# First graph layer of a four-layer network: 8 of 104 edge groups kept on chip and summed by TensorE, instead of being sent to DRAM by accumulating scatters

## The chip, the cores and the metric

The kernel runs on one core of a Trainium2 chip. The metric is the device time of one execution in microseconds (us), as the median of several runs. TensorE (PE), VectorE (DVE), ScalarE (ACT), GpSimd (POOL) and SyncE (SP) run side by side and meet at semaphores.

## What is computed

A graph has N = 3125 nodes with 128 features, and 53125 edges (50000 drawn ones and one loop for each node), sorted by `dst`. Four layers follow each other, each as x = layernorm(x + layer(x)). Only the first, layer 0, is touched by the change:

```python
support = x @ W
msgs = support[col] * vals[:, None]               # col = dst (sorted), vals = edge_weight
out = jax.ops.segment_sum(msgs, row, num_segments=N)   # row = src (in no order)
x = _layernorm(x + out + b)
```

So every edge reads the row of a node of a sorted list, scales it, and adds it to the row of a node in no order. The product with W is linear and is taken after the sum. Layer 1 is an attention layer with a feed-forward part, layer 2 holds two graph-attention steps with a softmax over edges, layer 3 is another attention layer.

## The kernel before

The edges are padded to 416 tiles of 128 edges (one edge for each partition), in 104 groups of G = 4 tiles. In layer 0 (the functions `send` of each engine) a group g passes these stations:

- SP: `fetch_sources` (L467) brings the group's 512 source numbers, the same on every partition; `fetch_window` (L451) brings for each tile the window of 128 consecutive rows of x in which its sorted `dst` lie.
- DVE: `make_hot` (L912) compares an iota with the edge's place in the window, for a 0/1 matrix; PE transposes it (L1309), ACT copies it out of PSUM (L651), and PE multiplies it with the window (`spread`, L1319), which gives each edge its row of x.
- ACT scales the rows by the edge weights into `msg` (L770). DVE finds (L928) which edges of one tile have the same source; PE sums these into one row with a matmul (`merge`, L1349, the tiles `psA<-msg,score`); ACT copies the merged rows to `rowbuf` (`copy_merged`, L781).
- DVE works out where each row goes (L936, L941: the first edge of a source gets the source's row, the others a spare row), and POOL sends each tile with one indirect DMA that adds into a DRAM table (`send`, L575). There are G = 4 tables `agg_table`, one for each k, so that two DMAs to the same table are a group apart; before sending to a table POOL waits until its last one has landed.

The order is made by these waits: `rows` has SLOTS = 4 places, so DVE (before L941) and ACT (before L781) wait until the scatter of four groups earlier has landed, and the other engines run at most some three groups ahead of POOL. PE works one group ahead in its first half: transposes and spread of g+1, then merge of g. Most engines run the groups as 4 written out, a loop over the middle ones, and 4 written out at the end. SP calls `load_rest` after the first four groups: a store, ten small loads, the whole of x (L434, L436) and 32 weights (L438). DVE calls `masks` (L888 to L907) before the last four groups, for the later layers.

At the very start SP issues the four DMAs that clear the tables (L419), from zeros in `nodebuf`. When all scatters have landed, SP loads the four tables back in 7 chunks (CHUNKS: six of 4 blocks of 128 nodes, one of 1 block), PE adds the four (`sum_tables`, L1363), ACT copies the sum, PE multiplies with W0 (L1369) and adds the bias as a matmul of one row (`add_row`, L1479), and DVE takes x + z and its statistics for the layer norm (L1166, L1126), block by block.

Of the kernel before, what the change touches and what calls it, by code (L numbers as in the profile page):

```python
# [42 lines left out]
LAG = SPAN + 4  # L43
STAGED = 3
# [7 lines left out]
def gnn_program(nc, a, out):  # L52
    ctx = ExitStack()
    with ctx:
# [77 lines left out]
        row_b0 = sb("row_b0", [1, D])  # L132
# [51 lines left out]
        prod = [sb(f"prod{i}", [P, G, D]) for i in range(2)]  # L184
        leaky = [sb(f"leaky{i}", [P, G, D]) for i in range(2)]
# [22 lines left out]
        s_wts = sem("weights_landed")  # L208
        s_pool = sem("pool_made")
# [110 lines left out]
        def col(name):  # L320
# [3 lines left out]
            (W0[:, :], a["L0_gnn_W"]),  # L324
# [4 lines left out]
            (row_b0[:, :], row("L0_gnn_b")),  # L329
# [17 lines left out]
        def per_group(names):  # L347
# [9 lines left out]
        SEND = {**SPREAD, **per_group("hot_ready spread_used matched place_ready within_ready off_ready "  # L357
                                      "merged merged_copied"),
                "rows_sent": [16 * NG] * G, "sources_landed": [16 * TURNS] * SLOTS}
# [4 lines left out]
        def per_chunk(names):  # L364
# [4 lines left out]
        n_ag, = shared("ag", [per_chunk("summed copied")])  # L369
        n_tr = shared("tr", [per_chunk("in_psum copied")] * 3)  # L370
        n_tr[2:2] = shared("fed_tr", [per_chunk("in_psum copied")])
        n_ff, = shared("ff", [{**LN, **per_chunk("gained fed_ready up_ready up_copied scaled v_ready stats3_ready var3_ready "
                                                 "std3_ready rstd3_ready coef3_ready")}])
# [37 lines left out]
        def _(sp):  # L411
# [5 lines left out]
            sp.wait_ge(s_pool, 1)  # L417
            for k in range(G):
                sp.dma_start(agg_table[k].rearrange("(p r) f -> p (r f)", p=P), zeros).then_inc(s_clear[k], 16)  # L419

            def load_rest():

                sp.wait_ge(s_cols, 1)
                sp.dma_start(rel_table.rearrange(by_rows, q=QUARTERS, r=ROWS), rel_rows).then_inc(s_rel, 16)
                for j, at in enumerate((0, 1, P, P + 1)):
                    sp.dma_start(ends_i[:, j, :],
                                 a["dst"][at:at + P * (TILES - 1) + 1:P].rearrange("(o t) -> o t", o=1)).then_inc(s_edges, 16)
                sp.wait_ge(s_rel, 16)
                sp.wait_ge(s_colsv, 1)
                for n, at in enumerate((1, 0, 2)):  # L430
                    for h in range(GHEADS):
                        sp.dma_start(near_dst[h * ST:(h + 1) * ST, n],
                                     a["dst"][at:at + EPAD].rearrange("(c j p) -> j c p", c=NSPAN, j=ST)).then_inc(s_edges, 16)
                sp.dma_start(xN[:, 0:FULLB, :], a["x"][0:FULLB * P, :].rearrange("(b p) f -> p b f", p=P)).then_inc(s_x, 16)  # L434
                sp.wait_ge(s_pool, 2)
                sp.dma_start(xN[0:TAILR, FULLB, :], a["x"][FULLB * P:N, :]).then_inc(s_x, 16)  # L436
                for dst, src in weight_loads:
                    sp.dma_start(dst, src).then_inc(s_wts, 16)  # L438
# [24 lines left out]
            def fetch_sources(i, s):  # L463

                g = SLOTS * i + s
                reached(sp, a_send.matched, g - SLOTS + 1)
                sp.dma_start(sources[s], a["src"][bass.ds(g * (G * P), G * P)].rearrange("(o e) -> o e", o=1)  # L467
                             .to_broadcast([P, G * P])).then_inc(a_send.sources_landed[s].sem, 16)
                fetch_window(a_send, a["x"], i, s)
            turns(sp, fetch_sources, load_rest)  # L470
            for k in range(G):
                sp.wait_ge(a_send.rows_sent[k].sem, a_send.rows_sent[k].base + 16 * NG)
# [56 lines left out]
        def _(pool):  # L529
# [36 lines left out]
            def send(i, s):  # L566

                ns, g = a_send, SLOTS * i + s
                pool.wait_ge(ns.place_ready.sem, ns.place_ready.base + g + 1)
                pool.wait_ge(ns.merged_copied.sem, ns.merged_copied.base + g + 1)  # L570
                for k in range(G):
                    if isinstance(i, int) and g == 0:
                        pool.wait_ge(s_clear[k], 16)
                    reached(pool, ns.rows_sent[k], 16 * g)
# [3 lines left out]
            for g in range(NG):  # L578
                send(*divmod(g, SLOTS))
# [50 lines left out]
        def _(act):  # L630
# [132 lines left out]
            def send(i, s):  # L763

                ns, g, par = a_send, SLOTS * i + s, s % 2
                next_hotT(ns, i, s)
                act.wait_ge(ns.spread_ready.sem, ns.spread_ready.base + g + 1)
                reached(act, ns.merged, g - 1)
                for k in range(G):
                    last = nc.scalar.activation(msg[par][:, k, :], psQ[par][:, k * D:(k + 1) * D], ACT.Copy,  # L770
                                                scale=weight[:, bass.ds(G * g + k, 1)])
                last.then_inc(ns.spread_used.sem, 1)
                if behind(i, s):
                    copy_merged(*behind(i, s))

            def copy_merged(i, s):
                ns, g, par = a_send, SLOTS * i + s, s % 2
                act.wait_ge(ns.merged.sem, ns.merged.base + g + 1)
                for k in range(G):
                    reached(act, ns.rows_sent[k], 16 * (g - SLOTS + 1))  # L780
                nc.scalar.copy(rows[s][:, 0:G * D], psA[par][:, 0:G * D]).then_inc(ns.merged_copied.sem, 1)  # L781
# [7 lines left out]

# [848 lines left out]
```

## Time and profile before

| | |
|---|---|
| median of 3 runs | 3474.82 us |
| lowest and highest | 3463.53 and 3485.34 us |
| the profiled execution | 3469.68 us |
| its span, first to last instruction | 3467.9 us |
| instructions | 60775 |
| mean granted TensorE clock | 0.811 of full speed |
| layer 0's scatters, first and last start | 34.20 and 838.64 us |
| what follows in layer 0, until the first gather of layer 1 | about 839 to 935 us |

The page of a profile gives each engine's busy time, the chain of work that ended last, and the groups of instructions; the trace can be asked for the instructions of a stretch in order of time, for the waits, and for one line's durations. An instruction's line (L575) is a line of the kernel below. "issue" as a releaser means that the engine waited for nothing that the profile shows. A float32 matmul appears as two instructions (x8 for four products).

### The profile page before, as it was taken

To read this page: it belongs to the slowest core of one execution; us is meant where nothing else is said; L and a number is where in the kernel's file an instruction comes from. 1 tells how busy PE (TensorE), PEld (TensorE's weight loads), DVE (VectorE), ACT (ScalarE), POOL (GpSimd) and SP (SyncE) were. 2 spreads that over 40 slices of the span, in tenths; PEclk is the share of its full clock that TensorE was granted. 3 is DMA by queue.
4 is the path that set the end of the run, shared out by engine and by line. 5 is a ranking of instruction groups with operands and counts; after the bars stand their busy time and mean duration, and the time that the engine had idled before them with its cause. 6 is when DMAs were issued, how large, how long until landed. Compare 5 with 4: busy or idle time off the path is not lost.

```text
span 3467.9 us, 60775 instructions
## 1 busy us (share of the span) xinstructions
PE 2320.0 (67%) x14138; PEld 2013.0 (58%) x14138; DVE 1948.8 (56%) x5784; ACT 1668.5 (48%) x3880; POOL 2327.4 (67%) x2123
## 2 busy tenths in 40 slices
PE   3666666653777777764677777567777756777776
PEld 3555555552566666653566666356666645666665
DVE  2222222222366666763577777447777765776676
ACT  2322222221365555633456665446665644665564
POOL 4888888885277777712777776177777705777773
PEclk8655555556899999987889888678888978999998
DMA  8666666665255555504666564365665505555552
GB/s 226 112 101 107 101 107 102 107 102 100 91 152 153 151 154 153 149 3 107 152 156 160 152 156 117 75 162 150 152 161 150 147 12 160 156 157 154 153 157 77
DMA packets 556721, 450.27 MB, mean 130 GB/s; under 512 B 106599, under 2 KB 475410, under 8 KB 556050
## 3 DMA queue, kind: packets, MB, share of 16 engines
q1 hardware_dynamic: 430098, 256.66, 27.4%
q0 software_dynamic: 126464, 191.83, 27.2%
q8 instruction: 59, 0.97, 0.1%
q14 instruction: 100, 0.82, 0.1%
HBM read 395.37 MB, written 52.38 MB: 129 GB/s over the span
## 4 chain that ended last, share of the span: by engine, by line
POOL 49%; issue 22%; PE 11%; DVE 7%; DMA 6%; SPq 2%; ACT 2%; DVEq 1%; POOLq 0%; ACTq 0%
POOL agg_table L575 16%; POOL rowbuf L562 16%; POOL nodebuf L598 12%; POOL rowbuf L598 5%; DMA rowbuf<-kv_table,idx 2%; PE psQ L1522 2%; PE psA L1397 2%; PE psA L1401 2%; DMA nodebuf<-xs_table,src_idx 1%; PE psQ L1409 1%; DVE nodebuf L1028 1%; DVE nodebuf L920 1%; SPq L451 1%; PE psA L1363 1%; DVE stats L1126 1%
## 5 line engine op out<-in xcount | busy, mean ns | idle before, releaser
L562 POOL DMA_INDIRECT rowbuf<-kv_table,idx x832 | 815.1, 980 | 317.8 <-issue 238.7
L598 POOL DMA_INDIRECT nodebuf<-xs_table,src_idx x608 | 598.5, 984 | 348.0 <-issue 179.8
L575 POOL DMA_INDIRECT agg_table<-rowbuf,place x416 | 661.4, 1590 | 172.2 <-issue 121.6
L1319 PE MATMUL psQ<-winbuf,hotT 128*128 128x128 f32 x2496 | 417.6, 319 | 299.9 <-ACT hotT L651 246.0
L651 ACT COPY hotT<-psT 128x512 f32<-128x512 f32 x312 | 182.6, 585 | 835.1 <-PE psT L1309 823.7
L1319 PEld LDWEIGHTS psQ<-winbuf,hotT 128*128 128x128 f32 x2496 | 359.7, 222 | 381.4 <-issue 323.4
L635 ACT ACTIVATE hot<-iota,dst_rel 128x128 f32<-128x128 f32 x1664 | 525.3, 386 | 9.3 <-PE psQ L1409 9.3
L1337 PE MATMUL psA<-hot,msg 128*128 128x128 f32 x1664 | 355.0, 296 | 131.7 <-DVE msg L973 128.0
L920 DVE TENSOR_TENSOR nodebuf<-nodebuf,psA 128x256 f32 x832 | 348.9, 419 | 57.1 <-DVE nodebuf L920 6.2
L1337 PEld LDWEIGHTS psA<-hot,msg 128*128 128x128 f32 x1664 | 263.0, 199 | 170.5 <-DVE nodebuf L920 122.1
L1349 PE MATMUL psA<-msg,score 128*128 128x128 f32 x832 | 203.3, 422 | 207.2 <-issue 146.2
L1397 PE MATMUL psA<-nodebuf,ident 128*128 128x260 f32 x608 | 221.4, 499 | 171.5 <-DMA nodebuf<-xs_table,src_idx 168.5
L1339 PE MATMUL psA<-hot,score 128*128 128x128 f32 x1664 | 335.8, 285 | 0.0
L1349 PEld LDWEIGHTS psA<-msg,score 128*128 128x128 f32 x832 | 176.3, 313 | 230.0 <-issue 228.0
L642 ACT ACTIVATE hot<-hot,ones 128x512 f32<-128x512 f32 x416 | 297.5, 715 | 7.6
L941 DVE TENSOR_TENSOR place<-off,src_f 128x4 int32<-128x4 f32 x104 | 17.3, 167 | 504.2 <-DMA agg_table<-rowbuf,place 503.1
L1401 PEld LDWEIGHTS psA<-winbuf,hotT 128*128 128x128 f32 x1664 | 283.0, 240 | 22.3
L951 DVE TENSOR_TENSOR prod<-rowbuf,psQ 128x512 f32<-128x512 f32 x208 | 143.1, 688 | 260.7 <-DMA rowbuf<-kv_table,idx 259.9
L1401 PE MATMUL psA<-winbuf,hotT 128*128 128x130 f32 x1664 | 277.0, 321 | 0.0
L1028 DVE TENSOR_TENSOR nodebuf<-nodebuf,psQ 128x128 f32 x832 | 235.2, 283 | 64.2 <-PE psQ L1409 18.0
L1409 PE MATMUL psQ<-hot,msg 128*128 128x128 f32 x1664 | 258.2, 304 | 13.9 <-DVE msg L1011 9.5
L1339 PEld LDWEIGHTS psA<-hot,score 128*128 128x128 f32 x1664 | 266.1, 201 | 0.0
(229 smaller groups left out, 3974.8 us busy)
## 6 DMA issues: line engine op xcount, KB each, us to landing
winbuf<-xd_table SPq DMA_DIRECT2D x832, 65.0 KB
winbuf<-q_table SPq DMA_DIRECT2D x832, 64.0 KB
nodebuf<-in_src SPq DMA_DIRECT2D x104, 256.0 KB, 3.6
winbuf<-in_x SPq DMA_DIRECT2D x416, 64.0 KB
prod<-rel_table SPq DMA_DIRECT2D x104, 256.0 KB
score<-rel_table SPq DMA_DIRECT2D x104, 256.0 KB, 3.7
rowbuf<-kv_table,idx POOLq DMA_INDIRECT x832
nodebuf<-xs_table,src_idx POOLq DMA_INDIRECT x608
```

Of the source, the lines that this page charges most:

```text
L562: pool.indirect_dma_start(out=rows[s][:, k * width:(k + 1) * width], out_offset=None, in_=table, in_offset=bass.IndirectOffsetOnAxis(ap=id ...
L575: pool.indirect_dma_start(out=agg_table[k], out_offset=bass.IndirectOffsetOnAxis(ap=place[s][:, k:k + 1], axis=0), in_=rows[s][:, k * D:(k ...
L598: pool.indirect_dma_start(out=slot[:, k, :], out_offset=None, in_=xs_table[n][:, :], in_offset=bass.IndirectOffsetOnAxis(ap=src_idx[:, G * ...
L635: last = nc.scalar.activation(hot[s][:, k, :], iota[:, :], ACT.Square, bias=rel(i, s, k), scale=-1.0)
L642: nc.scalar.activation(flat, flat, ACT.Relu, bias=ones[:, 0:1], scale=-1.0).then_inc(ns.hot_ready.sem, 1)
L920: V.tensor_tensor(d, d, psS[s % 2][:, k], ALU.add).then_inc(ns.acc_written.sem, 1)
L1319: last = mm(psQ[par][:, k * D:(k + 1) * D], hotT[par][:, k, :], window[s][:, k, :], start=True, stop=True)
L1337: last = mm(psS[par][:, k, 0, :], messages(s, k), hot[s][:, k, :], start=True, stop=True)
L1339: last = mm(psS[par][:, k, 1, :], weights(par, k), hot[s][:, k, :], start=True, stop=True)
L1349: last = mm(psA[par][:, k * D:(k + 1) * D], matched[par][:, k, :], msg[par][:, k, :], start=True, stop=True)
L1401: last = mm(psZ[par][:, k, 0:GW], hotT[par][:, k, :], wide_window[s][:, k, :], start=False, stop=k % 2 == 1)
L1409: last = mm(psQ[m % 2][:, k * P:(k + 1) * P], msg[m % 2][:, k, :], hot[m % SLOTS][:, k, :], start=True, stop=True)
```

## The change

Eight groups (g = 2, 5, ..., 23, `DENSE`) are not sent. ACT writes their scaled rows, unmerged, to `dense_rows` in `nodebuf` (`keep_rows`). From group 24 on, these 32 tiles are summed into all 25 blocks of nodes. For a tile and a chunk of 512 nodes DVE makes a matrix of 0 and 1 by comparing `wide_iota` with the edge's source less the chunk's first node (`make_spots`, one `tensor_scalar` of 128x512), and PE multiplies the tile's rows with it, accumulating over the 32 tiles in PSUM (`sum_spots`). This is cut into 100 batches (two tiles of width 512, or eight tiles of width 128 for the last chunk), spread by `DUE` over the groups 24 to 97. After a chunk's last batch ACT copies the sum (`copy_dense`), PE multiplies it with W0 (`project_dense`) and DVE adds it to x (`add_dense`). The bias is added to x by one DVE instruction (`add_first_bias`), and the matmuls of `add_row` go.

Besides: the layer's loops are written out for all engines; the clearing DMAs are issued by ACT; SP's `load_rest` is cut into 11 parts, one after every fourth group; x comes in three parts; W0 and the bias have a semaphore of their own.

```diff
+LEAD = 11
+DENSE = tuple(range(2, 24, 3))
+SENT = tuple(g for g in range(NG) if g not in DENSE)
+DTILES = len(DENSE) * G
+SPOTS = 3
+ROOM = 1024
+WIDTHS = [nb * P for _, nb in CHUNKS]
+BATCHES = [(c, t, ROOM // WIDTHS[c]) for c in range(len(CHUNKS)) for t in range(0, DTILES, ROOM // WIDTHS[c])]
+FROM, UNTIL = DENSE[-1] + 1, NG - 6
+DUE = [FROM + n * (UNTIL - FROM) // len(BATCHES) for n in range(len(BATCHES))]
...
+        spots = [prodbuf[:, :], leakybuf[:, :], nodebuf[:, 6144:6144 + ROOM]]
+        dense_T = [rowspace[:, i * 4 * P:(i + 1) * 4 * P] for i in range(2)]
+        wide_iota = nodebuf[:, 6144 + ROOM:6144 + ROOM + 4 * P]
...
-            sp.wait_ge(s_pool, 1)
-            for k in range(G):
-                sp.dma_start(agg_table[k].rearrange("(p r) f -> p (r f)", p=P), zeros).then_inc(s_clear[k], 16)
...
+            for g in range(NG):
+                if g in SENT:
+                    fetch_sources(SENT.index(g))
+                fetch_window(a_send, a["x"], *divmod(g, SLOTS))
+                if g % SLOTS == SLOTS - 1 and g // SLOTS < LEAD:
+                    load_rest(g // SLOTS)
...
@@ block.scalar
+            def keep_rows(g):
+                ns, d = a_send, DENSE.index(g)
+                act.wait_ge(ns.spread_ready.sem, ns.spread_ready.base + g + 1)
...
+                for k in range(G):
+                    last = nc.scalar.activation(dense_rows[d][:, k, :], psQ[g % 2][:, k * D:(k + 1) * D], ACT.Copy,
+                                                scale=weight[:, G * g + k:G * g + k + 1])
+                last.then_inc(ns.spread_used.sem, 1)
...
+            def copy_dense(c):
+                reached(act, dense.summed, sum(1 for batch in BATCHES if batch[0] <= c))
+                reached(act, dense_z.z_ready, c - 1)
+                nc.scalar.copy(dense_T[c % 2][:, 0:WIDTHS[c]], up_psum[c % 2][:, 0:WIDTHS[c]]).then_inc(dense.copied.sem, 1)
...
+            act.wait_ge(s_pool, 1)
+            for k in range(G):
+                act.dma_start(agg_table[k].rearrange("(p r) f -> p (r f)", p=P), zeros).then_inc(s_clear[k], 16)
...
@@ block.vector
+            def make_spots(n):
+                c, t, count = BATCHES[n]
+                width, room = WIDTHS[c], spots[n % SPOTS]
+                reached(dve, dense.summed, n - SPOTS + 1)
+                for j in range(count):
+                    last = V.tensor_scalar(room[:, j * width:(j + 1) * width], wide_iota[:, 0:width], src_near[:, c, t + j:t + j + 1],
+                                           None, ALU.is_equal)
+                last.then_inc(s_spots, 1)
+
+            def add_first_bias():
...
+                link(V.tensor_tensor(xN[:, :, :], xN[:, :, :], bc_b0[:, :].unsqueeze(1).to_broadcast([P, NB, D]), ALU.add))
...
-            turns(dve, send, late=masks)
+            for g in range(NG):
+                if g in SENT:
+                    match(g)
+                next_hot(g)
+                if g in SENT:
+                    find_places(g)
...
+                for n in range(len(BATCHES)):
+                    if DUE[n] == g:
+                        make_spots(n)
...
+                if g == SLOTS * (TURNS - 1) - 1:
+                    masks()
...
@@ block.tensor
+            def sum_spots(n):
+                c, t, count = BATCHES[n]
+                width, room = WIDTHS[c], spots[n % SPOTS]
+                pe.wait_ge(s_spots, n + 1)
...
+                for j in range(count):
+                    d, k = divmod(t + j, G)
+                    last = mm(up_psum[c % 2][:, 0:width], dense_rows[d][:, k, :], room[:, j * width:(j + 1) * width],
+                              start=t + j == 0, stop=t + j == DTILES - 1)
+                last.then_inc(dense.summed.sem, 1)
...
             def project_sums(z, b):
                 c, j = divmod(b, 4)
-                mm(z, agg_T[c % 2][:, j, :], W0[:, :], start=True, stop=False)
-                return add_row(z, row_b0[0:1, :])
+                return mm(z, agg_T[c % 2][:, j, :], W0[:, :], start=True, stop=True)
...
+                if g in SENT:
+                    merge(g)
+                for n in range(len(BATCHES)):
+                    if DUE[n] == g - 1:
+                        sum_spots(n)
+                if g - 3 in FILLED:
+                    project_dense(FILLED.index(g - 3))
```

## Rows read from the trace of the kernel before

**Rows 1.** The page: the chain that ended last, by engine, and L575's group over the whole span.
```profile
POOL 49%; issue 22%; PE 11%; DVE 7%; DMA 6%; SPq 2%; ACT 2%; DVEq 1%; POOLq 0%; ACTq 0%
L575 POOL DMA_INDIRECT agg_table<-rowbuf,place x416 | 661.4, 1590 | 172.2 <-issue 121.6 <-ACT rowbuf L781 44.1 <-DMA agg_table<-rowbuf,place 6.4
```
**Rows 2.** The waits from 100 to 770 us: who waited for whom, us, times, longest.
```profile
DVE place L941 <- DMA agg_table<-rowbuf,place: 467.4, 88, 5.7
...
POOL agg_table L575 <- issue: 105.5, 346, 0.3
```
**Rows 3.** The line L575 from 100 to 770 us: durations in ns, min/median/max.
```profile
L575 POOL DMA_INDIRECT agg_table<-rowbuf,place x356: 1552/1553/2032, 99.2 to 768.8; - x178
```
**Rows 4.** SP and POOL in order of time, 27 to 82 us: start, us, instruction.
```profile
36.65 7.36 SPq L436 DMA_DIRECT2D xN<-in_x  x1
60.73 0.34 SPq L467 DMA_DIRECT2D nodebuf<-in_src  x1
...
57.04 1.55 POOL L575 DMA_INDIRECT agg_table<-rowbuf,place  x1 [0.30 <-issue]
74.82 1.55 POOL L575 DMA_INDIRECT agg_table<-rowbuf,place  x1 [16.23 <-ACT rowbuf L781]
```
**Rows 5.** The start: POOL's first scatter, and the line L419 with its landings (min/median/max).
```profile
34.20 1.77 POOL L575 DMA_INDIRECT agg_table<-rowbuf,place  x1 [27.60 <-ACT rowbuf L781]
...
L419 SPq DMA_DIRECT2D agg_table<-nodebuf x4: 372/712/1223, 3.7 to 5.6; - x4
...
DMA to landing us min/median/max: 6.2/11.6/16.7
```
**Rows 6.** One scatter of POOL and the DVE instruction beside it, 92 to 104 us.
```profile
101.04 1.97 POOL L575 DMA_INDIRECT agg_table<-rowbuf,place  x1 [0.30 <-issue]
...
100.90 0.69 DVE L912 TENSOR_TENSOR hot<-iota,dst_rel 128x512 f32<-128x512 f32 x1
```
**Rows 7.** POOL and then DVE in order of time during `masks`, 776 to 798 us.
```profile
778.04 3.18 POOL L575 DMA_INDIRECT agg_table<-rowbuf,place  x1 [0.30 <-issue]
781.52 1.55 POOL L575 DMA_INDIRECT agg_table<-rowbuf,place  x1 [0.30 <-issue]
...
777.90 1.88 DVE L888 TENSOR_TENSOR touch_fwd<-nodebuf 64x1664 bf16<-64x1664 int32 x1
...
781.62 0.58 DVE L891 TENSOR_SCALAR far_fwd<-touch_fwd 64x1664 bf16<-64x1664 bf16 x1
...
782.31 0.66 DVE L893 TENSOR_SCALAR apart_fwd<-same_fwd 64x1664 bf16<-64x1664 bf16 x1
```
**Rows 8.** DVE's lines L870 and L912: durations in ns, min/median/max.
```profile
L870 DVE TENSOR_SCALAR to_spare<-src_f,spare_f x1: 427/427/427, 12.8 to 12.8; 128x416 f32<-128x416 f32 x1
L912 DVE TENSOR_TENSOR hot<-iota,dst_rel x104: 677/686/724, 13.9 to 797.9; 128x512 f32<-128x512 f32 x104
```
**Rows 9.** PE's groups of instructions by shape, 100 to 770 us: count, busy us, mean ns, idle before.
```profile
L1349 PE MATMUL psA<-msg,score 128*128 128x128 f32 x712 | 182.7, 438 | 182.0 <-issue 122.4 <-DVE score L928 59.6
L1319 PE MATMUL psQ<-winbuf,hotT 128*128 128x128 f32 x712 | 160.1, 396 | 70.0 <-ACT hotT L651 70.0
L1309 PE MATMUL psT<-ident,hot 128*128 128x128 f32 x356 | 94.4, 421 | 0.0
```
**Rows 10.** Four passes 512 columns wide (two products), in layer 1, twice.
```profile
1512.69 1.98 PE L1578 MATMUL psA<-nodebuf,W 128*128 128x512 f32 x4 [1.20 <-ACT nodebuf L802]
1533.65 3.43 PE L1578 MATMUL psA<-nodebuf,W 128*128 128x512 f32 x4 [7.13 <-ACT winbuf L810]
```
**Rows 11.** Stretches: us, busy of PE, PEld, DVE, ACT, POOL (count), granted clock, DMA share, GB/s.
```profile
400.00:500.00 100.00, 61.56 (x265) 53.32 (x263) 27.46 (x151) 29.35 (x79) 83.86 (x54) 0.57 0.63 103
...
1200.00:1300.00 100.00, 74.17 (x543) 66.23 (x542) 70.32 (x158) 58.98 (x135) 76.22 (x79) 0.96 0.56 152
```
**Rows 12.** POOL's last scatter, and one bias product in the chain that ended last.
```profile
838.64 1.55 POOL L575 DMA_INDIRECT agg_table<-rowbuf,place  x1 [0.30 <-issue]
...
901.84 0.43 PE psA L1479 x2
```

## What is predicted, before the run

> **What bounds the kernel now.** The page's chain of work is read first: POOL leads it, and the scatters of L575 cost 661.4 us of POOL in all [rows 1]. They fill layer 0 from 34.20 us [rows 5] to 838.64 us [rows 12], so the reader looks at that stretch alone. In its middle, 100 to 770 us, the waits say who is late: DVE stood 467.4 us before L941 until a scatter had landed, while POOL's own idle time is "issue", at most 0.3 us before each scatter [rows 2]. So POOL never lacked rows, and everything else follows it. A scatter takes 1.55 us in the median [rows 3] and 0.30 us of issue lies before it [rows 2, 4], together 1.86 us, or 7.43 us for a group. TensorE is 62% busy there, but at a granted clock of 0.57, which is mostly its lower level of 1.2 GHz [rows 11].
>
> Two more things are to be seen. POOL stood still once, 16.23 us before the scatter at 74.82 us, because SP had no time for windows: after the fourth group it worked through its loads and took up the groups again at 60.73 us; the load of x alone held its queue for 7.36 us [rows 4]. And the scatters' mean is 1590 ns where the median is 1553 [rows 1, 3]: 416 x 0.037 = 15.4 us are stretches. Where they come from is seen in one: a scatter that starts at 101.04 us, inside a DVE comparison of two SBUF tensors that ends at 101.59, takes 1.97 us, 0.42 more [rows 6]. During `masks` one that starts inside a comparison of 1.88 us takes 3.18 us [rows 7].
>
> **What the change removes.** 8 x 4 = 32 scatters go: 32 x 1.86 = -59.4 us, as long as POOL stays the bound. SP's loads come in parts between groups, so the stop goes: 74.82 - (57.04 + 1.86) = -15.9 us. It could come back in part where SP issues a third of x, but rows for three groups lie ready then, so I keep between -10 and -16. The start: ACT now issues the clears, and SP's first windows don't queue behind them. POOL can't start before the last clear has landed, at latest 5.6 + 16.7 = 22.3 us, against 34.20 now [rows 5]: between 0 and -12 us. The rows must still pass five stations, and the engines of the DMA are the same, so I take -4.
>
> After the scatters, 25 pairs of bias passes go from PE, 0.43 us each, and they lie in the chain [rows 12]: 25 x 0.43 = -10.8. Some of it may turn into waits for ScalarE and DVE; I take -9, with 0 as the other end.
>
> **What it adds to DVE.** 96 batches have two comparisons of 128x512, 4 have eight of 128x128. The nearest row is L870, a `tensor_scalar` with the same operands at 416 columns: 0.43 us. A two-tensor operation of 512 columns takes 0.69 [rows 8]. So between 0.43 and 0.69 each, and I take 0.5: 192 x 0.5 + 32 x 0.2 = 102 us, over the 74 groups from 24 to 97, which POOL makes 550 us long. DVE is busy for 27 of 100 us there [rows 11], so 0.27 x 550 + 102 = 251 us of 550 fit. What is queued behind them on DVE is the next group's match; PE waits for it, but both are groups ahead of POOL, so it costs nothing while the cover of some three groups, 22 us, stands.
>
> They do cost through POOL. A scatter that starts inside a DVE operation which holds it waits for that operation's end [rows 6, 7]. If the comparisons hold POOL the same way, DVE is in one for 102 / 550 = 19% of the time, and a scatter that hits one loses half of it: 74 x 4 x 0.19 x 0.25 = 14 us. They can also line up, since DVE wakes at a landing: then each of 74 groups loses a whole comparison, and once more in the shifted `make_hot`, (0.5 + 0.4) x 74 = 67 us less what is lost today. They can also cost nothing, if a comparison with one tensor doesn't hold POOL. And of the 15.4 us, some part goes with the loops. I take +10, and 0 to +40 as ends. The seven additions of `add_dense` and the bias on all of x (128x3200; by L912's 0.69 us for 512, some 4.3 us) hold two or three scatters: +2.
>
> **What it adds to PE.** Per group now: (182.7 + 160.1 + 94.4) / 89 = 4.9 us busy, and 70.0 / 89 = 0.8 us of waiting for the copied transposes [rows 9]. A batch of two tiles is four passes of 512 columns: 3.43 us at the lower level, 1.98 at the upper, as layer 1 shows both [rows 10]. With 96 / 74 = 1.3 batches a group: 4.9 + 0.8 + 4.5 = 10.2 us a group if the clock stays low, above POOL's 7.43; at full clock 4.9 x 0.57 = 2.8 (an estimate that scales the work with the granted clock) + 0.8 + 2.6 = 6.2 us, below it. So this hangs on the clock. The trace has a stretch that is like it: 74 of 100 us busy, granted 0.96 [rows 11]. In layer 0 PE idles in long pieces in each group, and is throttled; the sums fill these pieces. I take the upper level, so PE is no bound and costs nothing.
>
> The Trainium skill (TensorE: Matmul & The Clock Gate, "HAM oscillation — how this bites in real kernels") says that pauses between bursts bring the lower clock back. The rows agree: 62% busy in pieces with 0.57 granted, 74% with 0.96. By that rule alone the sum would not change.
>
> ACT has 7 copies more, and the other parts (places, projections) are hidden likewise; of the written-out loops I expect no cost: the loops' branches go, and layer 2 is written out already.
>
> **The sum.** -59.4 - 15.9 - 4 - 9 + 10 + 2 = -76.3 us. The profiled execution's time was 3469.7 us, so 3393 us; it was 5.1 us below the median of the runs, and against 3474.8 the forecast is 3398 us. Nothing after layer 0 changes.
>
> **The rivals.**
> 1. *PE becomes the bound* (the other sign). If the clock stays as it is in layer 0, a group takes 10.2 us instead of 7.43 over 74 groups: +205 us, so 3398 + 205 = 3603 us. It is slower than before as soon as a group takes more than 7.43 + 77 / 74 = 8.5 us. For it speaks the clock of 0.57 at 62% busy. Against it: at 10.2 us a group PE would be without pauses, and such a PE isn't throttled in layer 1. 5 in 100.
> 2. *Every comparison holds POOL for its whole length.* POOL is in a scatter 1.55 of 1.86 us, so 0.83 x 102 = 85 us instead of 10: 3473 us, no change. Against it: at 781.52 us a scatter of 1.55 us ran beside two `tensor_scalar` of 0.58 and 0.66 us, and was not stretched at all, where one that starts in a two-tensor operation was [rows 7]. Those were bf16 on 64 partitions, which leaves some room. 7 in 100.
>    The Trainium skill (SBUF — State Buffer, "SBUF: two separate sides" and "Who interferes with whom") speaks for this rival: a `tensor_scalar` in a two-port mode locks GpSimd out, and descriptors of its DMAs can't be written meanwhile. The measured scatter at 781.52 us doesn't show it.
> 3. *The early groups can't feed POOL.* From group 0 to 23 POOL sends 16 of 24 groups, so the others must make a group in 16 x 7.43 / 24 = 4.95 us. PE needs now 4.9 + 0.8 less a third of the merges, 182.7 / 89 / 3 = 0.7: 5.0 us at the low clock. If a group takes 6 us there, 24 x 1.05 = 25 us of the gain is lost: 3423 us. For it speaks that SP has its loads in between. 12 in 100.
> 4. *The scatters and comparisons line up:* +30 more, 3428 us. 8 in 100.
>
> **How the numbers follow.** The forecast has 68 in 100: 3398 us. Its own range goes from the best bounds (-59.4 - 16 - 12 - 10.8 + 2: 3379) to +40 in the port and 0 after the scatters (3437). Rivals 3 and 4 lie inside; rivals 1 and 2, 12 in 100, lie outside. For the spread of the runs, 0.3% each way, I take 3372 to 3445 us. About 1%, 35 us, is what a measurement of this kernel can tell from no change; so faster by over 1% is under 3440: 0.68 + 0.12 + 0.08 less 0.02 at the edge = 0.86. Within 1%: rival 2 and that edge, 0.09. Slower: 0.05.
>
> **What would show it.** POOL's last scatter should start near 838.6 - 67 = 771 us, the first near 30, no gap of over 5 us between; 384 scatters with a median of 1553 ns and a mean near 1.60 us; a granted clock of 0.9 or more from about 250 to 760 us and PE some 70% busy; the comparisons at 0.43 to 0.5 us; from the last scatter to layer 1's first gather some 9 us less than now. POOL waiting for the copied rows (L781) from 250 us on would show rival 1; before 170 us, rival 3. A median of scatters well above 1.6 us shows rival 2. The forecast is wrong first of all if POOL's pace isn't kept when DVE and PE are twice as busy.

## The result, and the profile after

The changed kernel takes 3388.5 us in the median of 4 runs (3383.9 to 3392.8), against 3472.9 us for the kernel before, measured beside it. The ratio is 0.9755 with a 95% interval of 0.9719 to 0.9791. That is 84 us less, where 77 had been forecast (3398 us).

The page of the changed kernel: the chain that ended last by engine, then the group of the scatters (line, engine, operation, count | busy us, mean ns | idle before, releaser).

```profile
POOL 46%; issue 22%; PE 14%; DVE 7%; DMA 7%; ACT 2%; SPq 1%; DVEq 0%; POOLq 0%; ACTq 0%
L610 POOL DMA_INDIRECT agg_table<-rowbuf,place x384 | 619.1, 1612 | 146.2 <-issue 107.3 <-ACT rowbuf L824 29.4 <-DMA agg_table<-rowbuf,place 9.6
```

POOL still leads the chain, with 384 scatters instead of 416. Their mean has risen from 1590 to 1612 ns [rows 1]. The waits of the changed kernel from 100 to 770 us (who waited for whom: us, times, longest):

```profile
DVE place L1010 <- DMA agg_table<-rowbuf,place: 364.5, 82, 9.1
...
POOL agg_table L610 <- issue: 98.2, 322, 0.3
```

This is the picture of [rows 2]: DVE waits for landings, 364 us instead of 467, and POOL for nothing but its own issue. Its first and its last scatter, and the first gather of layer 1, in order of time:

```profile
35.07 1.77 POOL L610 DMA_INDIRECT agg_table<-rowbuf,place  x1 [28.47 <-ACT rowbuf L824]
...
770.38 1.55 POOL L610 DMA_INDIRECT agg_table<-rowbuf,place  x1 [0.30 <-issue]
...
851.05 3.19 POOL L597 DMA_INDIRECT rowbuf<-kv_table,idx  x1 [19.43 <-DMA idx<-src_idx]
```

Before, these stood at 34.20 [rows 5], 838.64 [rows 12] and 935.37 us. So 68.3 us are won until the last scatter, and 16.1 us between it and layer 1 (80.67 us instead of 96.73). From there to the end the profiled execution before took 2532.5 us and the one after 2539.8. Nothing is changed there, and the eleven variants below have 2528 to 2543 us, so this is how far one execution stands from another. With these 7.3 us the sum is -77.1 us, the difference of the two profiled spans (3467.9 and 3390.8 us). The medians differ by 84 us, which is what the first two terms give.

TensorE's clock came out as forecast. Stretches of the changed kernel (us; busy of PE, PEld, DVE, ACT, POOL; granted clock, DMA share, GB/s):

```profile
200.00:300.00 100.00, 71.88 (x332) 47.03 (x332) 41.80 (x168) 25.84 (x74) 83.85 (x51) 0.91 0.62 110
...
400.00:500.00 100.00, 74.82 (x347) 48.92 (x345) 42.76 (x185) 29.28 (x83) 83.86 (x54) 0.91 0.64 104
```

In [rows 11] the second of these had 61.56 us of PE at 0.57. Now it has 74.82 us at 0.91. POOL's 83.86 us are the same to the hundredth: its pace was kept although DVE went from 27 to 43 us and PE had a third more instructions. The level lasts as long as the sums do, whose last comparison starts at 698.3 us: from 700 to 760 us the granted clock is 0.69.

### The profile page after: what moved, and what is told of

Its sections match the earlier page's. It is cut to its first block, busy times and chain, and to the rows that moved or that the text cites. A ratio compares the mean times of both kernels' runs of the same rounds, so it can differ in the third digit from the quotient of the medians.

```text
span 3390.8 us, 59501 instructions
## 1 busy us (share of the span) xinstructions
PE 2352.0 (69%) x14522; PEld 1963.2 (58%) x14522; DVE 2030.2 (60%) x5947; ACT 1659.9 (49%) x3879; POOL 2294.6 (68%) x2091
## 4 chain that ended last, share of the span: by engine, by line
POOL 46%; issue 22%; PE 14%; DVE 7%; DMA 7%; ACT 2%; SPq 1%; DVEq 0%; POOLq 0%; ACTq 0%
POOL rowbuf L597 16%; POOL nodebuf L633 14%; POOL agg_table L610 11%; POOL rowbuf L633 4%; PE psA L1479 2%; PE psQ L1653 2%; DMA rowbuf<-kv_table,idx 2%; DMA agg_table<-rowbuf,place 2%; DMA nodebuf<-xs_table,src_idx 2%; PE psA L1531 1%; PE psA L1535 1%; PE psA L1467 1%; PE psQ L1543 1%; PE psQ L1436 1%; DVE nodebuf L981 1%
## 5 line engine op out<-in xcount | busy, mean ns | idle before, releaser
L597 POOL DMA_INDIRECT rowbuf<-kv_table,idx x832 | 826.1, 993 | 317.5 <-issue 243.9
L610 POOL DMA_INDIRECT agg_table<-rowbuf,place x384 | 619.1, 1612 | 146.2 <-issue 107.3
L1436 PE MATMUL psQ<-winbuf,hotT 128*128 128x128 f32 x2496 | 363.5, 290 | 269.6 <-ACT hotT L686 245.0
L1436 PEld LDWEIGHTS psQ<-winbuf,hotT 128*128 128x128 f32 x2496 | 311.8, 196 | 337.2 <-issue 307.7
L1049 DVE TENSOR_TENSOR prodbuf<-rowbuf,psQ 128x512 f32<-128x512 f32 x208 | 143.0, 688 | 270.5 <-DMA rowbuf<-kv_table,idx 268.8
L1535 PEld LDWEIGHTS psA<-winbuf,hotT 128*128 128x128 f32 x1664 | 285.5, 241 | 22.7
L1089 DVE SCALAR_TENSOR_TENSOR leakybuf<-psA,att 128x512 f32<-128x512 f32 x208 | 143.3, 689 | 210.6 <-PE psA L1535 194.1
L633 POOL DMA_INDIRECT rowbuf<-xs_table,src_idx x224 | 219.9, 982 | 68.3 <-issue 66.1
```

Source lines behind the costliest of these rows:

```text
L597: pool.indirect_dma_start(out=rows[s][:, k * width:(k + 1) * width], out_offset=None, in_=table, in_offset=bass.IndirectOffsetOnAxis(ap=id ...
L610: pool.indirect_dma_start(out=agg_table[k], out_offset=bass.IndirectOffsetOnAxis(ap=place[s][:, k:k + 1], axis=0), in_=rows[s][:, k * D:(k ...
L633: pool.indirect_dma_start(out=slot[:, k, :], out_offset=None, in_=xs_table[n][:, :], in_offset=bass.IndirectOffsetOnAxis(ap=src_idx[:, G * ...
L1436: last = mm(psQ[par][:, k * D:(k + 1) * D], hotT[par][:, k, :], window[s][:, k, :], start=True, stop=True)
L1535: last = mm(psZ[par][:, k, 0:GW], hotT[par][:, k, :], wide_window[s][:, k, :], start=False, stop=k % 2 == 1)
```

## The experiments

All variants are edits of the changed kernel, and each was timed in three rounds beside the kernel before. "Last scatter" is the start of POOL's last scatter, 770.4 us in the changed kernel.

### What the kept groups are worth alone

```diff
-DENSE = tuple(range(2, 24, 3))
+DENSE = ()
-DUE = [FROM + n * (UNTIL - FROM) // len(BATCHES) for n in range(len(BATCHES))]
+BATCHES, DUE, FILLED = [], [], []
```

(the waits on them are taken out too)

> The changed kernel with no group kept on chip: all 104 are sent, the comparisons, their products and the additions of their sums are gone; the written-out loops, the spread loads, the bias in VectorE and the clears issued by ScalarE stay. Theory (GpSimd's scatters are the bound, at 1.86 us each): 32 scatters come back, 59.4 us, less the 6.7 us by which the changed kernel's scatters are stretched more than before, so about +54 us on the changed kernel: 3442 us, some 31 us less than before (15.9 of the stop at 59 us, 16 after the last scatter). The granted clock of layer 0 falls back to 0.5 to 0.6. Rival (the products kept on chip cost something that doesn't show in the scatters): the difference to the changed kernel is well below 50 us.

Measured: 3444.7 us, ratio to before 0.9915 (0.9891 to 0.9939). That is 56 us above the changed kernel, where 54 were expected. Its last scatter starts at 822.0 us, 51.7 us later than the changed kernel's, and the two spans differ by 51.8: the 59.4 us of the scatters, less 9.5 us by which the kept groups' kernel stretches its scatters more (22.7 us in all against 13.2), plus some 2 us of gaps, 3.3 of them one late landing at 286.5 us in this variant. Its row of the page, and the stretch of 400 us in the middle:

```profile
L605 POOL DMA_INDIRECT agg_table<-rowbuf,place x416 | 659.2, 1585 | 157.8 <-issue 123.7
```
```profile
300.00:700.00 400.00, 250.86 (x1063) 218.47 (x1064) 107.73 (x584) 118.69 (x323) 335.32 (x213) 0.56 0.63 107
```

The same stretch of the changed kernel:

```profile
300.00:700.00 400.00, 298.36 (x1396) 201.39 (x1396) 171.78 (x752) 113.05 (x318) 336.00 (x211) 0.89 0.63 104
```

So about two thirds of the gain, 52 to 56 of 84 us, is the 32 scatters, and 28 to 33 us come from the rest of the change (by the traces 16.6 until the last scatter and 16.2 behind it). The first of the busy times, PE's, shows the trade: with 333 instructions more PE is busy only 47.5 us longer, while the granted clock goes from 0.56 to 0.89. DVE, the third, has 64 us more. The kept groups paid for a good part of their matmuls by filling PE's pauses. That the kept groups' work did it, and not the written-out loops, is shown by the 0.56: this variant has those loops too.

### SyncE's loads in one piece

```diff
-                if g % SLOTS == SLOTS - 1 and g // SLOTS < LEAD:
-                    load_rest(g // SLOTS)
+                if g == SLOTS - 1:
+                    for turn in range(LEAD):
+                        load_rest(turn)
```

> The changed kernel with SyncE's other loads all issued after the fourth group, as before the change. Theory: the stop of GpSimd at about 59 us comes back, 16 us, all of it, since rows for three groups are ready at most: +14 to +18 us on the changed kernel. Rival (the dense groups 2 and 5 would hide part, since GpSimd is sent only two groups of three): the stop starts later or earlier by a group but SyncE's queue is as long; then +8 to +12 us.

Measured: 3415.0 us, 26.5 us above the changed kernel, more than expected. POOL in order of time:

```profile
50.93 1.55 POOL L611 DMA_INDIRECT agg_table<-rowbuf,place  x1 [0.31 <-DMA agg_table<-rowbuf,place]
75.69 1.55 POOL L611 DMA_INDIRECT agg_table<-rowbuf,place  x1 [23.20 <-issue]
```

The stop is back, and it is 23.20 us instead of 16.23 [rows 4]. Before, POOL sent the twelve scatters of three groups and then stopped, from 58.6 us on. Here group 2 is one of the kept ones, so POOL had only the eight scatters of two groups, and the stop begins one group earlier. It ends at the same time, 75 us. The last scatter starts at 793.6 us, 23.2 later, and the spans differ by 23.0; the rest of the 26.5 is spread of the runs. Spreading the loads is thus worth 16 us against the kernel before, as forecast (`none_kept` spreads them and has no stop), and 23 us once groups are kept. The rival, that the kept group hides part of the stop, had the sign wrong.

### The bias as a product

```diff
-                link(V.tensor_tensor(xN[:, :, :], xN[:, :, :], bc_b0[:, :].unsqueeze(1).to_broadcast([P, NB, D]), ALU.add))
...
-                return mm(z, agg_T[c % 2][:, j, :], W0[:, :], start=True, stop=True)
+                mm(z, agg_T[c % 2][:, j, :], W0[:, :], start=True, stop=False)
+                return mm(z, ones[0:1, :], bc_b0[0:1, :], start=False, stop=True)
```

> The changed kernel with the bias added again by a product of one row (1x128 weights) behind each product with W0, instead of by VectorE. In the traces the stretch from the last scatter to the first gather of layer 1 is 96.7 us before and 80.7 us after, 16.0 us less, where I had counted 25 pairs of bias passes at 0.43 us, 10.8 us. Theory A: the pair of bias passes costs 0.43 us and also slows the pair with W0 beside it (0.42 us before, some 0.22 after), so the stretch gets 15 us longer. Theory B: the other 5 us came from elsewhere (TensorE's clock at the start of the stretch, DMA landing earlier); then it gets 10 to 11 us longer.

The second variant has, in place of the last line, a product over all 128 partitions:

```diff
+                return mm(z, ident[:, :], bc_b0[:, :], start=False, stop=True)
```

> As bias_by_row, but the bias comes from a full product: the identity as weights and the bias on all 128 partitions. The same number of passes. Theory A1 (what is slow is changing between weights of one row and weights of 128 rows): a pass takes some 0.12 us, as in the sums of the tables, and 50 passes cost 6 us or less in the stretch from the last scatter to layer 1. Theory A2 (what is slow is alternating products of two kinds, or two products in one accumulation): it is as slow as bias_by_row, +15 us.

Measured, one row: 3398.8 us, and the stretch from the last scatter to layer 1 is 97.0 us, 16.3 more than the changed kernel's. Measured, full product: 3389.1 us, and the stretch is 84.6 us, 4.0 more. PE in order of time, the variant with one row:

```profile
786.16 0.49 PE L1503 MATMUL psA<-W,prodbuf 128*128 128x128 f32 x2
786.58 0.48 PE L1504 MATMUL psA<-bc_b,ones 1*128 1x128 f32 x2
786.99 0.49 PE L1503 MATMUL psA<-W,prodbuf 128*128 128x128 f32 x2
```

The variant with the full product:

```profile
786.14 0.39 PE L1504 MATMUL psA<-bc_b,ident 128*128 128x128 f32 x2
786.37 0.39 PE L1503 MATMUL psA<-W,prodbuf 128*128 128x128 f32 x2
786.59 0.39 PE L1504 MATMUL psA<-bc_b,ident 128*128 128x128 f32 x2
```

And the changed kernel, where only the products with W0 are left:

```profile
789.24 1.06 PE L1504 MATMUL psA<-W,prodbuf 128*128 128x128 f32 x8
790.13 3.74 PE L1498 MATMUL psA<-ident,nodebuf 128*128 128x128 f32 x32
```

Read the start times, not the durations. With one row, a pair starts every 0.42 us, the pairs with W0 too. With full products a pair starts every 0.22 us, and without the bias four pairs take 790.13 - 789.24 = 0.89 us, the same 0.22 each. The granted clock is 1.00 in all three stretches. So theory A holds, and A2 falls: it isn't the number of passes, nor two products in one accumulation, but the one-row product between two full ones, and the product beside it pays as well. Whether the change of the weights' rows does it, as A1 says, or the one row of the operand that streams past them, or whether one-row products in a row would be slow as well, isn't separated: in both variants weights and moving rows have the same count, and no run has several one-row products of 128 columns behind each other. Per block the bias cost 0.42 + 0.20 = 0.62 us, and 25 blocks 15.5 us of the measured 16.1.

Both variants also lose the long DVE instruction that adds the bias to all of x. It was not free either. The changed kernel:

```profile
247.38 4.29 POOL L610 DMA_INDIRECT agg_table<-rowbuf,place  x1 [0.30 <-issue]
...
246.75 3.48 DVE L1033 TENSOR_TENSOR xN<-xN,bc_b 128x3200 f32<-128x3200 f32 x1
```

A scatter that starts in it is held nearly to its end, 2.7 us. Without it the last scatter starts at 766.0 us (one row) and 767.2 us (full product), though 2.1 of the first one's 4.4 us are an earlier first scatter. The full product, 4.0 us, and this instruction, some 3 us, cost about the same, and the two kernels are equal in their medians.

### Does a comparison hold a scatter, and for how long?

```diff
+                    more = V.tensor_scalar(again, wide_iota[:, 0:width], src_near[:, c, t + j:t + j + 1], None, ALU.is_equal)
                     last = V.tensor_scalar(room[:, j * width:(j + 1) * width], wide_iota[:, 0:width], src_near[:, c, t + j:t + j + 1],
                                            None, ALU.is_equal)
```

> The changed kernel with each comparison of the 0/1 matrices made a second time, into memory that nobody reads. In the changed kernel's trace the scatters are stretched by 22 us in all (384 x (1612 - 1553) ns), some 6 us of it where a comparison was running as the scatter started. Theory (a scatter is held only if a VectorE operation of this kind is running at its start, and until that operation's end): 104 us more of comparisons give 5 to 15 us more of stretches: 3394 to 3404 us. Rival 2 of the prediction (the scatter is held for the comparisons' whole length): 0.83 x 104 = 86 us more: 3475 us. Third (VectorE is late with the matrices and TensorE with the sums): the waits would show it; it isn't expected at 60% busy.

```diff
-                    last = V.tensor_scalar(room[:, j * width:(j + 1) * width], wide_iota[:, 0:width], src_near[:, c, t + j:t + j + 1],
-                                           None, ALU.is_equal)
+                    last = V.tensor_tensor(room[:, j * width:(j + 1) * width], wide_iota[:, 0:width],
+                                           src_near[:, c, t + j:t + j + 1].to_broadcast([P, width]), ALU.is_equal)
```

> The changed kernel with each comparison as a tensor_tensor of two SBUF tensors (the source number broadcast along the row) instead of a tensor_scalar. It should last 0.69 us instead of the 0.53 us measured, and hold a scatter that starts in it, as the 0/1 matrices of the groups do. Theory: the hold depends on the length only, 0.69 / 0.53 squared = 1.7 times the 6 us that comparisons cost now: 3 to 10 us more, 3391 to 3399 us. Rival (a tensor_scalar with one tensor holds less than a tensor_tensor): 15 to 30 us more.

Measured: 3396.5 us with the comparisons twice, 8 more, and 3399.0 us with two tensors, 10.5 more. These differences are about as large as the spread of each kernel's four runs (9 to 13 us), so the traces have to say what they consist of. The mean scatter is 1626 and 1635 ns instead of 1612, so the stretches of all scatters are 5.5 and 9 us longer, and the last scatter starts at 776.2 and 777.3 us. Rival 2 would have made 86 us of the first, far outside any spread. Setting the two engines' instructions beside each other in order of time: in the changed kernel 33 of the 384 scatters start inside a comparison and are stretched by 6.2 us together; 31 start inside `make_hot`, 6.7 us; 41 inside a match, 2.7 us. With twice the comparisons it is 81 and 15.1 us, with two tensors about 60 and 15 us. So a `tensor_scalar` with one tensor does hold a scatter that starts in it, as a `tensor_tensor` does, and not beyond its own end. Of the changed kernel's 22.7 us of stretches only 0.6 us, in four scatters, have no DVE operation running at the start. In the doubled variant the comparisons cost 8.9 us more and the other operations 3.4 us less, since all of them stand elsewhere against POOL.

The scatters and the comparisons in the changed kernel, a group of two batches:

```profile
307.29 1.55 POOL L610 DMA_INDIRECT agg_table<-rowbuf,place  x1 [0.30 <-issue]
309.14 1.73 POOL L610 DMA_INDIRECT agg_table<-rowbuf,place  x1 [0.30 <-issue]
...
307.92 0.65 DVE L1026 TENSOR_SCALAR prodbuf<-nodebuf,src_near 128x512 f32<-128x512 f32 x1
...
308.98 0.47 DVE L1026 TENSOR_SCALAR leakybuf<-nodebuf,src_near 128x512 f32<-128x512 f32 x1
```

The comparison at 308.98 us is running when the scatter of 309.14 starts: the scatter is 0.18 us longer. The one at 307.92 us starts in the middle of the scatter before; that scatter is not longer, but the comparison is, 0.65 us instead of 0.47.

### TensorE with more than its share

```diff
-                    last = mm(up_psum[c % 2][:, 0:width], dense_rows[d][:, k, :], room[:, j * width:(j + 1) * width],
-                              start=t + j == 0, stop=t + j == DTILES - 1)
+                    for again in range(2):
+                        last = mm(up_psum[c % 2][:, 0:width], dense_rows[d][:, k, :], room[:, j * width:(j + 1) * width],
+                                  start=t + j + again == 0, stop=t + j + again == DTILES)
```

> The changed kernel with each product of kept rows and 0/1 matrix made and added twice (the kept edges count double in the result, so its output isn't the reference's). TensorE is busy 298 of 400 us in the changed kernel, 5.5 us a group, at a granted clock of 0.89. Another 1.3 x 1.98 = 2.6 us a group makes 8.1, and 0.8 us of waiting for the copied transposes: 8.9 us, above GpSimd's 7.43. Theory: TensorE becomes the bound, its clock is granted in full, and a group takes 8.0 to 8.9 us over 74 groups: 40 to 110 us more, 3430 to 3500 us, and GpSimd waits for the copied rows. Rival (the waits are filled, and GpSimd still sets the pace): less than 10 us more.

Measured: 3403.4 us, 15 more, between the theory's 40 to 110 and the rival's 10. The last scatter starts at 781.4 us, 11.0 later. The stretch in the middle, the waits there, and a gap of POOL:

```profile
300.00:700.00 400.00, 361.07 (x1569) 219.91 (x1569) 164.58 (x696) 107.72 (x307) 329.06 (x205) 1.00 0.60 100
```
```profile
DVE leakybuf L1026 <- PE psA L1480: 64.0, 19, 5.9
```
```profile
647.97 1.55 POOL L610 DMA_INDIRECT agg_table<-rowbuf,place  x1 [1.97 <-issue]
```

TensorE is the bound here: it is busy 90% of the time at a granted clock of 1.00, DVE waits for it before it can make the next matrices, and POOL has twelve gaps of 0.6 to 2 us, which make 10 us. The first of them is at 487 us.

The theory was too high in three ways. A group takes PE 8.0 us and not 8.9 (ACT's copies of the transposed matrices, one for each group, have this distance from group 24 to group 97). The 5.5 us that PE is busy in the changed kernel were taken as work, although part of it ran at the lower level, and four passes cost 1.72 us instead of 1.98 when they follow each other closely:

```profile
641.07 3.60 PE L1480 MATMUL psA<-leakybuf,nodebuf 128*128 128x512 f32 x8
644.50 0.60 PE L1426 MATMUL psT<-ident,hot 128*128 128x128 f32 x4
```

(eight passes in 644.50 - 641.07 = 3.43 us). Second, POOL's own group takes 7.6 us there with its stretches, and not 7.43: the difference is 0.4 us a group, some 27 us over 74 groups. Third, PE was ahead. From its transposes to the same group's first scatter it is 31 us at group 40 and 20 us at group 64, where it stays: 11 us of lead were used up before POOL had to wait. So the mechanism was right, and its size was not.

### Ten groups kept

```diff
-DENSE = tuple(range(2, 24, 3))
+DENSE = tuple(range(2, 32, 3))
```

> The changed kernel with ten groups kept (2, 5, ..., 29) instead of eight; the two more lie in memory that layer 0 no longer needs. 120 wide batches over 68 groups are 1.76 a group instead of 1.30. Theory: TensorE has 5.5 + 0.46 x 1.98 = 6.4 us a group, still below 7.43, so eight scatters less are 8 x 1.86 = 14.9 us less: 3372 to 3377 us. Rival (TensorE with its 0.8 us of waiting, 7.2 us a group, and jitter, falls behind GpSimd in places): 0 to 10 us less.

Measured: 3384.6 us, ratio to before 0.9744 (0.9727 to 0.9760), only 4 us below the changed kernel. The last scatter starts at 761.3 us, 9.1 earlier instead of 14.9. PE is no bound (322 of 400 us busy at 0.94), and POOL's gaps are those of the changed kernel, 1.8 us in all instead of 1.1. What is missing shows in the page:

```profile
L611 POOL DMA_INDIRECT agg_table<-rowbuf,place x376 | 613.0, 1630 | 143.3 <-issue 105.1
```

376 scatters at 1630 ns instead of 384 at 1612: the stretches grew from 22.7 to 29.0 us, 6 us of the 15. Comparisons cost 10.1 us instead of 6.3 and `make_hot` 11.0 instead of 6.7, so both are hit more often than a quarter more comparisons would explain. The other 5 us between 9.1 and 4 aren't in layer 0's scatters; the spread of the runs, 9 to 10 us for each kernel, is larger than that.

### The clears at the start

```diff
@@ block.sync
+            sp.wait_ge(s_pool, 1)
+            for k in range(G):
+                sp.dma_start(agg_table[k].rearrange("(p r) f -> p (r f)", p=P), zeros).then_inc(s_clear[k], 16)
```

> The changed kernel with the four clearing DMAs issued by SyncE ahead of the first windows, as before the change. The first scatter starts at 35.07 us in the changed kernel and at 34.20 before, so the move to ScalarE bought nothing, where I had counted 4 us. Theory: the windows wait for the same 16 DMA engines whichever queue the clears come from, so there is no difference: within 3 us of the changed kernel. Rival: the move did help, and something else took it back; then 3 to 8 us more.

```diff
@@ block.scalar
             act.wait_ge(s_pool, 1)
+            for s in range(2):
+                act.wait_ge(a_send.window_landed[s].sem, a_send.window_landed[s].base + 16 * G)
             for k in range(G):
```

> The changed kernel with ScalarE issuing the clears only when the windows of groups 0 and 1 have landed. Theory (6.8 MB of clears in front of the first windows hold them for some 16 us, and the first scatter needs the first rows more than it needs the clears): the windows land near 12 to 15 us instead of 24 to 28, the first table is cleared some 6 to 10 us later, and the first scatter starts at 24 to 30 us instead of 35: 5 to 10 us less, 3378 to 3384 us. Rival (the clears, now last, are what the scatters wait for): the first scatters come one at a time as the tables are cleared, and the gain is 0 to 3 us.

Measured: 3392.0 us with the clears on SP again, within the spread of the changed kernel, and the first scatter at 36.3 us. Which queue issues them makes no difference that these runs show. With the clears later 3389.7 us. POOL in order of time:

```profile
32.00 1.77 POOL L610 DMA_INDIRECT agg_table<-rowbuf,place  x1 [25.41 <-ACT rowbuf L824]
...
42.08 1.68 POOL L610 DMA_INDIRECT agg_table<-rowbuf,place  x1 [2.71 <-DMA agg_table<-rowbuf,place]
...
51.36 1.55 POOL L610 DMA_INDIRECT agg_table<-rowbuf,place  x1 [1.56 <-issue]
```

The first scatter comes 3 us earlier, but two gaps of 2.7 and 1.6 us follow, and nothing is won: the last scatter starts at 770.1 us. SP shows what is slower instead:

```profile
23.06 11.81 SPq L444 DMA_DIRECT2D endbuf<-in_dst  x4
```

Four small loads that take SP 2.5 us in the changed kernel take 11.8 us here, where the clears have just been issued, and the next groups' windows wait behind them. In both places that were tried the clears cost about the same.

Both together:

> Ten groups kept and the clears later, the two variants that should each be faster than the changed kernel. Ten kept groups gave 4 us in the medians (9 at the last scatter). Theory: the gains add, since one is at the start and the other in the middle: 9 to 14 us less than the changed kernel, 3375 to 3380 us. If clears_later gains nothing, this one is at 3385.

Measured: 3381.8 us, ratio 0.9731 (0.9699 to 0.9764), about 7 us below the changed kernel and the lowest median of all. Its interval covers that of ten groups alone, and since the later clears alone give nothing, it is to be read as that variant once more: some 4 to 7 us for two more groups.

## Why the prediction was right, point by point

- **What bounds layer 0.** Right. POOL's busy share and its issue waits are unchanged, and each scatter taken away is 1.86 us: between none and eight groups kept lie 56 us in the medians and 51.7 at the last scatter, for 59.4 less 9.5 of additional stretches and some 2 of gaps.
- **32 scatters, -59.4, and the stop, -15.9.** Right. Without the spread loads the stop is back. The remaining gaps of the changed kernel are 0.63 and 1.02 us.
- **The start, -4.** Wrong: +0.9. I had taken SP's queue for what held the windows, and said at the same time that the DMA engines are the same. The run with the clears on SP shows that the queue makes no difference (36.3 and 35.07 us). That the clears' traffic on the same DMA engines is what holds the windows fits the run with the clears later, where the first scatter comes at 32.0 us and four small loads take SP 11.8 us instead of 2.5; it isn't shown further.
- **Comparisons against scatters, +10 out of 0 to 40, and bias and additions, +2.** The stretches before were 15.4 us and are 22.7 after: +7.3 for both terms together, where 12 had been forecast. The reasoning (a hold only at a scatter's start, for the operation's rest) was tested by two variants and held. The comparisons' duration was 0.48 us in the median, for 0.5 taken. What was counted wrongly is which operations pay: comparisons cost 6.2 us, while `make_hot` cost 9.3 us before and 6.7 after, since DVE's instructions have moved against POOL's. The bias instruction took 3.48 us (4.3 forecast) and held one scatter for 2.7; the seven additions held none. That the comparisons don't line up with the scatters was a choice between two cases without a row for it; the trace shows it only afterwards.
- **After the scatters, -9.** Too small: -16.1. The step that failed is the price of one bias pair: I took its own 0.43 us from the chain [rows 12] and left the product beside it at its old price, while that one went from 0.42 to 0.22 us. This term is most of the difference between 3398 and 3388.5 us.
- **PE isn't the bound, because its clock rises.** Right: granted 0.90 between 200 and 700 us, and 0.56 in the variant without kept groups. The sign given for it, 0.9 or more until 760 us, holds only while there are sums: 0.69 from 700 us on. How near the edge lies was seen by doubling the sums: 15 us are lost, not hundreds. Rival 1 with its 205 us assumed that the clock stays low while PE has no pauses, and no run shows such a state.
- **Rival 2** fell with the doubled comparisons (8 us in the medians and 5.8 at the last scatter, for 86). **Rival 3** (early groups starve POOL) didn't come about: in the changed kernel there is no gap over 0.7 us before 200 us. In the variant with the loads in one piece it is seen in small, as 7 us more of a stop. **Rival 4** (lining up, 30 us more) didn't come about either; ten kept groups, with 29 us of stretches, go a small step that way.

The sum by measured terms: -59.4 - 15.9 + 0.9 + 7.3 until the last scatter, less about 1 us of POOL's other gaps, is -68.1, for -68.3 in the traces; and -16.1 behind it: -84 us. Against the forecast's -76.3 the start is 4.9 us worse and the stretches are 4.7 us better, and that these two cancel is luck. What is left is the price of the bias products, 7.1 us, and the gaps, 1.

## What to carry to other kernels

When one engine issues work at a fixed price, count its instructions, and let idle engines take some over even at a bad rate: a kept group takes 27 us of matmuls on PE (217 us in all) and 14 us of comparisons on DVE (112 us in all), and it still pays against its 7.4 us on POOL, because it costs POOL only 1.2 us of stretches. Matmuls added into pauses can raise TensorE's granted clock: here it went from 0.56 to 0.89, so their price at the lower level would have forecast a loss. And when a matmul is removed, look at the start times of its neighbours too: with a one-row product beside it a full one takes 0.42 us from start to start, instead of 0.22.

## What was not expected of the hardware

- Products with weights of 1x128 between products with weights of 128x128 make a pair start every 0.42 us; with all weights 128x128 a pair starts every 0.22 us, for the same count and the same columns, at a granted clock of 1.00 in both runs.
- The hold between VectorE and GpSimd goes both ways. A scatter that starts while a comparison runs waits for its end (0.18 us longer in the example above). A `tensor_scalar` that starts at certain times within a scatter is longer itself: 0.65 us instead of 0.47 here. Of the changed kernel's 159 comparisons of 512 columns that start during a scatter, 42 of the 47 that start 0.4 to 0.8 us after it take over 0.5 us (up to 0.82), and so do 48 of the 51 that start 1.2 to 1.3 us after it (up to 0.58); of the other 61 none does, nor of the 33 that start outside a scatter. The durations of the line in the changed kernel (min/median/max, ns):

```profile
L1026 DVE TENSOR_SCALAR prodbuf<-nodebuf,src_near x80: 278/481/821, 136.5 to 698.3; 128x512 f32<-128x512 f32 x64, 128x128 f32<-128x128 f32 x16
```

  With two tensors the same comparison takes 685 ns in the mean in all three places, and shows no such stretch:

```profile
L1026 DVE TENSOR_TENSOR prodbuf<-nodebuf,src_near 128x512 f32<-128x512 f32 x54 | 34.7, 685 | 0.0
```

  The Trainium skill (SBUF — State Buffer, "SBUF: two separate sides") says that the pair of ports which these engines share is locked by whoever comes first, and that the other one waits. These rows agree with a lock of that kind; but it lasts only for parts of a scatter, and that descriptors can't be written beside a two-port operation would have cost 86 us, where 8 were measured. What a scatter does in the two stretches of time in which comparisons get longer isn't seen in the trace, and no run was made to find it out.
